# Layer norm, Gaussian attention and FFN on eight cores: refining 1/deviation on GpSimd, kernel rows on ScalarE alone, six slots of normalised tiles, b2 added after the projection

## What was changed

From tile 5 on the Newton step of 1/deviation runs on GpSimd (`root`), and ScalarE takes its Ln from the variance itself with the epsilon as bias; ScalarE's first guess for tiles 10 to 16 comes one turn of its loop earlier (the turn of tile 6 makes two). The Gaussian rows are written by ScalarE alone: the sign goes into the Square's scale, the normaliser into the Exp's bias. There are six slots of normalised tiles. b2 is loaded after the output weights and added by GpSimd between the projection's addition and the FFN's; the first piece of w1 no longer waits for the output weights to land.

```diff
...
+NP = 5
+NSLOT = 6
...
+    xntm = [at(f"xntm{i}", 1024, BF16, ATT_AT + (0, 2048, 4096, 6144, 28672, 30720)[i]) for i in range(NSLOT)]
...
-            sync.wait_ge(s_x[9], 16)
-            sync.dma_start(b2_sb[:, :], b2t[:, :]).then_inc(s_b2, 16)
             sync.wait_ge(s_x[NT - 1], 16)
-            sync.wait_ge(s_b2, 16)
             for t in range(XT, NT):
                 sync.wait_ge(s_xn, t + 1)
                 sync.dma_start_transpose(
                     xn.rearrange("p (c n) -> p c n", c=8)[:, :, t * 128:(t + 1) * 128],
-                    xntm[t % 4][:, :]).then_inc(s_xd[t - XT], 16)
+                    xntm[t % NSLOT][:, :]).then_inc(s_xd[t - XT], 16)
+            sync.wait_ge(s_wout, 16)
+            sync.dma_start(b2_sb[:, :], b2t[:, :]).then_inc(s_b2, 16)
...
             g.iota(g0[:, :], pattern=[[-1, GW]], base=REACH[3], channel_multiplier=1,
                    allow_small_or_imprecise_dtypes=True).then_inc(s_iota, 1)
-            g.wait_ge(s_iota, 1)
-            g.wait_ge(s_small, 16)
-            g.tensor_scalar(gs[:, :], g0[:, :], small_sb[:, 32:33], None, op0=ALU.mult).then_inc(s_g, 1)
-            for k in range(4):
-                inv = float(np.float32(1.0 / (STD[k] * math.sqrt(2.0 * math.pi))))
-                g.wait_ge(s_pexp, k + 1)
-                g.tensor_scalar(prob[:, POFF[k]:POFF[k] + PCOL[k]], pex[k][:, :], inv, None,
-                                op0=ALU.mult).then_inc(s_prob, 1)
+            def root(t):
+                r, q, ve1 = rs[:, t:t + 1], nw[:, t:t + 1], ve[:, t:t + 1]
+                g.wait_ge(s_r0, t + 1)
+                g.tensor_scalar(ve1, mv[:, 2 * t + 1:2 * t + 2], float(np.float32(EPS)), None, op0=ALU.add)
+                g.tensor_tensor(q, r, r, op=ALU.mult)
+                g.drain()
+                g.tensor_tensor(q, q, ve1, op=ALU.mult)
+                g.drain()
+                g.tensor_scalar(q, q, -0.5, 1.5, op0=ALU.mult, op1=ALU.add)
+                g.drain()
+                g.tensor_tensor(r, r, q, op=ALU.mult).then_inc(s_root, 1)
+            for t in range(NP, NT):
+                root(t)
             g.wait_ge(s_xd[NT - 1 - XT], 16)
             g.dma_start(wout_sb.rearrange("p (c n) -> p c n", c=8),
...
             g.wait_ge(s_vmm, len(VORDER))
-            g.wait_ge(s_wout, 16)
             load_w1(0)
-            g.wait_ge(s_b2, 16)
-            for o in range(NO):
-                g.wait_ge(s_xn, o + 1)
-                g.tensor_tensor(acc[o][:, :], acc[o][:, :], b2_sb[:, :], op=ALU.add).then_inc(s_xb, 1)
             g.wait_ge(s_amm, 32)
             load_w2(0)
             load_w1(1)
+            g.wait_ge(s_b2, 16)
+            for o in range(NO):
+                g.wait_ge(s_y, 2 * (o + 1))
+                g.tensor_tensor(acc[o][:, :], acc[o][:, :], b2_sb[:, :], op=ALU.add).then_inc(s_xb, 1)
             g.wait_ge(s_omm, 32)
             load_w2(1)
...
+                if t >= NP:
+                    v.bn_aggr(mv[:, 2 * t:2 * t + 2], st6[t % 2][:, :]).then_inc(s_var, 1)
+                    return
                 v.bn_aggr(mv[:, 2 * t:2 * t + 2], st6[t % 2][:, :])
...
             def normalise(t):
                 r, q = rs[:, t:t + 1], nw[:, t:t + 1]
-                v.wait_ge(s_r0, t + 1)
-                v.scalar_tensor_tensor(q, r, ve[:, t:t + 1], r, op0=ALU.mult, op1=ALU.mult)
-                v.drain()
-                v.tensor_scalar(q, q, -0.5, 1.5, op0=ALU.mult, op1=ALU.add)
-                v.drain()
-                v.tensor_mul(r, r, q)
-                v.drain()
-                if 4 <= t < XT + 4:
-                    v.wait_ge(s_xt, t - 3)
-                elif t >= XT + 4:
-                    v.wait_ge(s_xd[t - 4 - XT], 16)
-                v.tensor_scalar(xntm[t % 4][:, :], xin(t)[:, :], mv[:, 2 * t:2 * t + 1], r,
+                if t >= NP:
+                    v.wait_ge(s_root, t - NP + 1)
+                else:
+                    v.wait_ge(s_r0, t + 1)
+                    v.scalar_tensor_tensor(q, r, ve[:, t:t + 1], r, op0=ALU.mult, op1=ALU.mult)
+                    v.drain()
+                    v.tensor_scalar(q, q, -0.5, 1.5, op0=ALU.mult, op1=ALU.add)
+                    v.drain()
+                    v.tensor_mul(r, r, q)
+                    v.drain()
+                if NSLOT <= t < XT + NSLOT:
+                    v.wait_ge(s_xt, t - NSLOT + 1)
+                elif t >= XT + NSLOT:
+                    v.wait_ge(s_xd[t - NSLOT - XT], 16)
+                v.tensor_scalar(xntm[t % NSLOT][:, :], xin(t)[:, :], mv[:, 2 * t:2 * t + 1], r,
                                 op0=ALU.subtract, op1=ALU.mult).then_inc(s_xn, 1)
...
                     v.wait_ge(s_omm, og + 1)
-                    if gq == 0:
-                        v.wait_ge(s_xb, o + 1)
                     v.tensor_tensor(dst, pb[og % 4][:, :], dst, op=ALU.add).then_inc(s_y, 1)
+            v.memset(eps_sb[:, :], float(np.float32(EPS)))
+            for k in range(4):
+                v.memset(lninv[:, k:k + 1], -math.log(STD[k] * math.sqrt(2.0 * math.pi)))
...
+                if g2 < 32 and col == 0:
+                    v.wait_ge(s_xb, o + 1)
                 v.wait_ge(s_f2, g2 + 1)
                 v.tensor_tensor(dst, pb[g2 % 4][:, 0:n], dst, op=ALU.add).then_inc(s_fin, 1)
...
             def rstd(t):
                 r = rs[:, t:t + 1]
                 sc.wait_ge(s_var, t + 1)
-                sc.activation(r, ve[:, t:t + 1], AF.Ln)
+                if t >= NP:
+                    sc.activation(r, mv[:, 2 * t + 1:2 * t + 2], AF.Ln, bias=eps_sb[:, 0:1])
+                else:
+                    sc.activation(r, ve[:, t:t + 1], AF.Ln)
                 sc.drain()
                 sc.activation(r, r, AF.Exp, scale=-0.5).then_inc(s_r0, 1)
...
             def kernel_row(k):
                 lo = REACH[3] - REACH[k]
                 if k == 0:
-                    sc.wait_ge(s_g, 1)
-                sc.activation(psq[k][:, :], gs[:, lo:lo + PCOL[k]], AF.Square,
-                              bias=one_sb[:, 0:1], scale=1.0 / STD[k])
+                    sc.wait_ge(s_iota, 1)
+                    sc.wait_ge(s_small, 16)
+                sc.activation(psq[k][:, :], g0[:, lo:lo + PCOL[k]], AF.Square,
+                              bias=one_sb[:, 0:1], scale=small_sb[:, 32 + k:33 + k])
                 sc.drain()
-                sc.activation(pex[k][:, :], psq[k][:, :], AF.Exp, scale=-0.5).then_inc(s_pexp, 1)
+                sc.activation(prob[:, POFF[k]:POFF[k] + PCOL[k]], psq[k][:, :], AF.Exp,
+                              bias=lninv[:, k:k + 1], scale=-0.5).then_inc(s_prob, 1)
...
+                if t <= 6:
                     rstd(t + 3)
+                if 6 <= t < NT - 4:
+                    rstd(t + 4)
                 value_out(2 * t + 9)
...
```

More of the change, by code:

```diff
@@ L76, in build_nc @@
     woutt = nc.dram_tensor("woutt", [D, D], F32, kind="ExternalInput").ap()
-    small = nc.dram_tensor("small", [128, 33], F32, kind="ExternalInput").ap()
+    small = nc.dram_tensor("small", [128, 36], F32, kind="ExternalInput").ap()
     b2t = nc.dram_tensor("b2t", [128, D], F32, kind="ExternalInput").ap()
@@ L91, in build_nc @@
     wout_sb = at("wout_sb", 8192, BF16, WOUT_AT)
-    xntm = [at(f"xntm{i}", 1024, BF16, ATT_AT + i * 2048) for i in range(4)]
+    xntm = [at(f"xntm{i}", 1024, BF16, ATT_AT + (0, 2048, 4096, 6144, 28672, 30720)[i]) for i in range(NSLOT)]
     g0 = at("g0", GW, F32, ATT_AT + 8192)
-    gs = at("gs", GW, F32, ATT_AT + 8192 + 1536)
     psq = [at(f"psq{k}", PCOL[k], F32, ATT_AT + 12288 + k * 1536) for k in range(4)]
-    pex = [at(f"pex{k}", PCOL[k], F32, ATT_AT + 18432 + k * 1536) for k in range(4)]
     xh = at("xh", 1024, F32, ATT_AT + 24576)
@@ L105, in build_nc @@
     id_sb = at("id_sb", 128, BF16, MISC_AT + 6144)
-    small_sb = at("small_sb", 33, F32, MISC_AT + 6400)
+    small_sb = at("small_sb", 36, F32, MISC_AT + 6400)
     one_sb = at("one_sb", 1, F32, MISC_AT + 7680)
+    eps_sb = at("eps_sb", 1, F32, MISC_AT + 7744)
+    lninv = at("lninv", 4, F32, MISC_AT + 7776)
     pre_sb = at("pre_sb", 1, F32, MISC_AT + 7712)
@@ L129, in build_nc @@
     s_w2 = [sem(f"s_w2{i}") for i in range(2)]
-    s_iota, s_g, s_pexp, s_prob = sem("s_iota"), sem("s_g"), sem("s_pexp"), sem("s_prob")
-    s_var, s_r0, s_xn = sem("s_var"), sem("s_r0"), sem("s_xn")
+    s_iota, s_prob = sem("s_iota"), sem("s_prob")
+    s_var, s_r0, s_root, s_xn = sem("s_var"), sem("s_r0"), sem("s_root"), sem("s_xn")
     s_xt, s_xfm = sem("s_xt"), sem("s_xfm")
@@ L240, in transposes @@
                     mm = pe.transpose(ptr[t % 2][:, dc * 128:(dc + 1) * 128],
-                                      xntm[t % 4][:, dc * 128:(dc + 1) * 128], id_sb[:, :])
+                                      xntm[t % NSLOT][:, dc * 128:(dc + 1) * 128], id_sb[:, :])
                 mm.then_inc(s_xt, 1)
@@ L516, in _ @@
                     xn_out(t + 1)
-                if t + 3 < NT:
+                if t <= 6:
                     rstd(t + 3)
+                if 6 <= t < NT - 4:
```

(5 more changed lines are left out.)

## The program it belongs to

```python
xn = (x - mean(x)) / sqrt(var(x) + 1e-5)
v = (xn @ input_weights.T).reshape(B, L, 8, 128).transpose(0, 2, 1, 3)
dist = k - q - offs          # offs = -1, -2, -4, -8, stds = 1, 2, 4, 8, both twice over
probs = 1 / (stds * sqrt(2 * pi)) * exp(-0.5 * (dist / stds) ** 2)
att = einsum('hqk,bhkd->bhqd', probs, v).transpose(0, 2, 1, 3).reshape(B, L, 1024)
out = x + att @ output_weight.T + relu(xn @ w1 + b1) @ w2 + b2
```

## Where the time went without the edit

| what | before |
|---|---|
| time, median of 3 runs | 601.51 us |
| profiled execution: its time, its span (core 2, the slowest) | 601.5 us, 600.0 us |
| spans of cores 0 to 7 | 596.6, 598.8, 600.0, 595.8, 594.8, 596.9, 594.4, 596.7 us |
| mean granted TensorE clock | 1.000, but 0.997 on cores 2 and 7 |
| busy share: PE, DVE, ACT, POOL | 98%, 29%, 23%, 10% |
| TensorE's wait for the output weights (L294), cores 0, 1, 2, 4, 6 | 1.7, 2.6, 3.3, 1.2, 0.9 us |
| TensorE's wait for transposed tiles by DMA (L256), cores 1, 2, 4, 6 | 2.3, 1.8, 0.5, 0.2 us |
| DMA rate in the slice from 30 to 45 us | 321 GB/s |
| first scaling of a kernel row on GpSimd (L196), 128x160 f32 | 0.60 us |
| refining on VectorE (L397 to L401), last tile | 70.05 to 70.88 us |
| b2's addition on GpSimd (L221), mean of 16 tiles | 2343 ns |

### One profiled run, no edit

How to read it: one execution, slowest core, us unless ns; L and a number is a source line. 1 busy time by engine, 2 the same in 40 slices (tenths; PEclk the granted TensorE clock), 3 DMA queues, 4 the chain that set the end, 5 groups by cost and what they waited for, 6 DMA issues and landing times.

```text
span 600.0 us, 7814 instructions; the slowest of 8 cores (594.4 to 600.0 us)
## 1 busy us (share of the span) xinstructions
PE 586.5 (98%) x3012; PEld 285.5 (48%) x3012; DVE 171.1 (29%) x315; ACT 136.8 (23%) x239; POOL 62.3 (10%) x56
## 2 busy tenths in 40 slices
PE   6998997999999999999999999999999999999998
PEld 6854473544444444444444444444444444444444
DVE  4687542543102030302122120303031211213033
ACT  2664650100240303031211213030302122120300
POOL 8000206990000000000000000000000000000000
PEclk9999998999999999999999999999999999999999
DMA  8994586409960000801700052080000000212034
GB/s 173 255 321 91 77 105 104 74 1 145 158 118 0 1 0 1 140 1 21 121 1 1 0 88 53 1 138 3 0 1 1 0 2 0 81 62 105 36 123 158
DMA packets 26420, 41.42 MB, mean 69 GB/s; under 512 B 9616, under 2 KB 9872, under 8 KB 26384
## 3 DMA queue, kind: packets, MB, share of 16 engines
q0 software_dynamic: 12752, 29.36, 26.9%
q1 hardware_dynamic: 13632, 11.55, 6.6%
HBM read 51.40 MB, written 8.39 MB: 100 GB/s over the span
## 4 chain that ended last, share of the span: by engine, by line
PE 86%; DMA 10%; POOL 2%; issue 0%; DVE 0%; ACTq 0%; ACT 0%; DVEq 0%; SPq 0%; POOLq 0%
PE pb L332 37%; PE pb L313 37%; PE pb L294 10%; DMA xh<-xp 6%; DMA wout_sb<-woutt 3%; PE pb L256 3%; POOL acc L168 1%; DMA xn<-xntm 1%; PE pb L276 1%; POOL win_sb L171 0%; DVE xntm L407 0%; ACTq L457 0%; DVE acc L449 0%; POOL i L177 0%; DVE nw L397 0%
## 5 line engine op out<-in xcount | busy, mean ns | idle before, releaser
L332 PE MATMUL pb<-w2p,hid 128*128 128x512 bf16 (+1 forms) x1032 | 223.5, 377 | 0.0
L313 PE MATMUL pb<-xn,w1p 128*128 128x512 bf16 x1024 | 223.5, 379 | 0.0
L449 DVE TENSOR_TENSOR acc<-pb,acc 128x512 f32<-128x512 f32 x129 | 88.7, 687 | 353.1 <-PE pb L332 353.1
L529 ACT ACTIVATE hid<-pb,small_sb 128x512 bf16<-128x512 f32 x128 | 87.9, 687 | 368.7 <-PE pb L313 368.7
L332 PEld LDWEIGHTS pb<-w2p,hid 128*128 128x128 bf16 x1032 | 101.1, 98 | 120.1
L313 PEld LDWEIGHTS pb<-xn,w1p 128*128 128x128 bf16 x1024 | 100.0, 98 | 121.0
L256 PE MATMUL pb<-win_sb,xn 128*128 128x512 bf16 (+1 forms) x336 | 60.8, 338 | 2.7 <-DMA xn<-xntm 1.8
L294 PE MATMUL pb<-wout_sb,att 128*128 128x512 bf16 x256 | 57.3, 387 | 3.3 <-DMA wout_sb<-woutt 3.3
L256 PEld LDWEIGHTS pb<-win_sb,xn 128*128 128x128 bf16 x336 | 32.3, 98 | 28.0 <-issue 3.6
L294 PEld LDWEIGHTS pb<-wout_sb,att 128*128 128x128 bf16 x256 | 25.4, 99 | 34.5 <-issue 5.8
L221 POOL TENSOR_TENSOR acc<-acc,b_sb 128x1024 f32<-128x1024 f32 x16 | 37.0, 2343 | 0.0
(11 more groups left out here) (33 smaller groups left out, 89.3 us busy)
## 6 DMA issues: line engine op xcount, KB each, us to landing
w1p<-w POOLq DMA_DIRECT2D x4, 2048.0 KB, 17.7
w2p<-w POOLq DMA_DIRECT2D x4, 2048.0 KB, 18.1
out<-acc SPq DMA_DIRECT2D x31, 256.0 KB, 2.0
acc<-xp POOLq DMA_DIRECT2D x15, 512.0 KB, 24.5
win_sb<-wint POOLq DMA_DIRECT2D x4, 512.0 KB, 14.8
wout_sb<-woutt POOLq DMA_DIRECT2D x1, 2048.0 KB, 19.0
acc<-xp SPq DMA_DIRECT2D x1, 512.0 KB, 4.2
xh<-xp POOLq DMA_DIRECT2D x1, 512.0 KB, 34.6
```

Source lines behind the costliest of these rows:

```text
L313: mm = pe.matmul(pb[4 + g1 % 4][:, :], w1p[p % 2][:, col:col + 128], xn[:, dc * TOK + c * 512:dc * TOK + (c + 1) * 512], start=(dc == 0), ...
L332: mm = pe.matmul(pb[g2 % 4][:, 0:n], hid[i % 2][:, b * 512 + tt * 128:b * 512 + (tt + 1) * 128], w2p[p % 2][:, b * 1024 + col:b * 1024 + c ...
L449: v.tensor_tensor(dst, pb[g2 % 4][:, 0:n], dst, op=ALU.add).then_inc(s_fin, 1)
L529: sc.activation(hid[i % 2][:, b * 512:(b + 1) * 512], pb[4 + g1 % 4][:, :], AF.Relu, bias=small_sb[:, blk:blk + 1]).then_inc(s_relu, 1)
```

## On the chip

Slower: a run takes 2.4% more time than it did.

The changed kernel took 615.42 us (median of 5 runs, 614.59 to 615.73), the kernel before 601.14 us (median of 5 runs). The ratio is 1.0237, with a 95% interval from 1.0222 to 1.0252: 14 us slower. In the experiments one of the 5 runs with semaphores (717.95 us) and one of the 14 of the kernel before (694.29 us) was slow, with a granted clock of 0.81 to 0.88 on the cores of one die; they count in the medians given there, but not in the ratios.

The account below looks back on a forecast made before the run. TensorE, busy 98%, bounds the kernel; the slowest core was to fall to 600.0 - 1.5 - 2.8 - 1.7 = 594.0 us, leaving cores 0 and 1 (594.9, 594.7) to set the time; with 1.5 us added, 596.5 us, range 594.2 to 599.8.

Parts of the forecast that it names:

- the price of the refinement on GpSimd: Newton refinement moved to GpSimd: four dependent steps, at most 2.4 us replacing 0.8 us on VectorE.
- The danger that was named: w1's first piece shares DMA engines with the output weights, landing up to 10 us later: about 606 us; slower 0.08.
- The first wait: TensorE's 1.8 us wait for the first DMA-transposed tile: b2 leaving the input tiles shrinks it by about 1.5 us.
- The second wait: TensorE's 3.3 us wait for the output weights: issued 3.4 to 5 us sooner, 2 to 3.3 us go.
- the earlier start of the transposes: Transposes after the last input tile start earlier without b2, counted together with the 3.5 us loop turn towards issuing weights sooner.
- The sum: Slowest core's span: 600.0 less 1.5 (first wait), 2.8 (second wait) and 1.7 (slow clock) gives 594.0 us.
- clock loss of 1.7 us: After the output-weights wait, 3.7 us at granted clock 0.56 lost about 1.7 us, expected to go with that wait.
- b2 can be added later at no cost: GpSimd's b2 addition, 2.3 us per tile, fits between projection and FFN and costs nothing.

## Review

### Why the prediction was wrong

It forecast 596.5 us (its own sum, 594.9 + 1.5, gives 596.4) and a gain of 5 us; the kernel took 615.42 us and lost 14 us.

The step that failed is the price of the refinement on GpSimd: "four dependent steps; a 128x160 scaling there took 0.60 us, so at most 2.4 us replace 0.8 us on VectorE". The steps were priced rightly, since with semaphores between them the refinement takes 1.40 us. What was left out are the drains between them, taken over from VectorE as if they were free on GpSimd too. GpSimd had issued 16 of the 17 input tiles by 13.9 us, the last landed at 48.2 us, and the first drain, at 31.97 us, held the engine until 49.1 us. VectorE could not normalise tile 5, and TensorE stood 16.9 us on the slowest core, 14.9 to 15.7 us on the other seven, and then ran 5.8 us at a granted clock of 0.70, another 1.7 us. That is the cause of the outcome: the first drain waited for GpSimd's own input loads, and TensorE stood 15 to 17 us behind it. With semaphore waits in place of the drains the kernel took 596.92 us, 0.9964 of the kernel before on the same chip; with the drains the ratio was 1.0237. So the drains cost about 1 - 0.9964/1.0237 = 2.7%, 16 us; this is an estimate, as the two ratios come from two sets of runs. With two drains put into the kernel before, at places where nothing waits, the next step started 1.0 and 0.2 us after GpSimd's own load had landed, which was 34.1 us and 18.3 us after its issue. And with all refinement back on VectorE, the rest of the change kept, the kernel took 598.45 us (ratio 0.9991): nothing else in the change costs the time.

The danger that was named was another. The first piece of w1, issued inside the flight of the output weights, was to delay them by up to 10 us if both shared the engines evenly. The weights took 16.2 to 20.2 us in the changed kernel against 16.3 to 19.0 us before, means of 18.5 and 17.5 us: at most about 1 us, and whether w1 is its cause was not tried.

A gain was there under the stall, but a smaller one than forecast: 2.2 us in place of 5, by the ratio's interval 1.1 to 3.2 us. Means over the 8 cores, in us, of one profiled execution each of two kernels that ran on the same chip:

| | before, with two drains where nothing waits | changed, semaphores for drains |
|---|---|---|
| transposes by DMA begin | 46.9 | 46.3 |
| output weights issued | 73.2 | 70.5 |
| their flight | 17.6 | 18.3 |
| TensorE's wait for them | 2.1 | 0.7 |
| TensorE's wait for DMA transposes | 0 | 0 |
| span | 595.0 | 593.4 |

- The first wait, for the first tile transposed by DMA, was to shrink by 1.5 us. The b2 load among the input tiles was priced at 1.6 us; leaving it out brought the transposes forward by 0.6 us. And in these runs the wait did not exist even with b2 there, so there was nothing to win.
- The second wait, for the output weights, was to shrink by 2 to 3.3 us with weights issued 3.4 to 5 us sooner. They were issued 2.7 us sooner, 0.6 us of that went into a longer flight, and the wait shrank by 1.3 us. The chain to the weights runs through TensorE's value products and not through the start of the transposes: on the slowest core of each kernel, the guess that comes one turn earlier has 80 products before it on that chain (17.28 us) and not 96 (20.73 us), which is 3.5 us less, and the way from the guess to the end of the written tile became 0.8 us longer (2.75 against 1.96 us). That makes the 2.7 us; the earlier start of the transposes, which the forecast added, is not on this chain.
- The sum was read from one profiled execution whose slowest core had both waits and a clock loss of 1.7 us (3.7 us at 0.56 give 1.6) at once. In the runs compared here the kernel before lay at 599.29 us to begin with, and 0.36% of that is the 2.2 us. That the kernel with semaphores, at 596.92 us, comes so near to the forecast of 596.5 us is therefore in part luck.
- The refinement on GpSimd seems to carry its part: with all tiles refined on VectorE the weights were issued at 72.0 us in the mean, with GpSimd and semaphores at 70.5 us. The two ratios, 0.9991 and 0.9964, have intervals that just overlap. With refinement on VectorE the chain to the weights runs through VectorE itself, on core 0 from 41 to 69 us with one tile about every 3.3 us and no pause to speak of; with GpSimd refining, it runs through TensorE's products as said above.
- That b2 can be added later at no cost was right: VectorE's 129 additions of the FFN waited 353.0 us in all, for TensorE alone, as before (353.1 us).

### What to carry to other kernels

A drain on GpSimd was here also a wait for the loads that it had queued: before small dependent steps move to the engine that issues the loads, look at which of them are in flight at that time. Order the steps by a semaphore that the step before raises; here that took the same 0.34 us from step to step as a drain with no load in flight, and nothing else waited. The Trainium skill (GPSIMD Engine Reference, 2.1 Instruction dispatch) asks for a wait on the producer's completion semaphore where an instruction of this engine reads partitions that another of the engine's inner cores wrote in the instruction before, since it can read stale bytes there. The refinement goes partition by partition, so it is not that case, and no run here shows such a read; but the form cost nothing.

And a gain that is summed from the waits of the slowest core of one execution is best taken as an upper bound: part of those waits may belong to that run, or to that set of runs, alone (the kernel before had a median of 601.14 us in one set and of 599.29 us in the other).

### What the runs showed of the hardware

- The step behind a drain on GpSimd started 0.2 to about 1.0 us after the last load that GpSimd had issued was in, on all eight cores (on the slowest ones 17.2 us held at 31.97 us, 17.56 us behind the output weights, and the signing at 47.88 us against 37.12 us without a drain). Whether the drain waits for the landing itself or for something that ends with it, no run separates. A transpose in flight on SyncE's queue did not hold it: 0.33 us from step to step.
- The steps ahead of the drain ran at once with input tiles still on their way, and so did the steps in the kernel without drains: loads in flight did not hold GpSimd's small steps, 0.18 to 0.21 us each at tile 5.
- After 16.7 us of an idle TensorE the granted clock was 0.70 over the next 5.8 us: 16 matmuls took 4.72 us there and 3.45 us one tile later. After the 2.0 us wait in the kernel with semaphores it stayed at 1.000.
